# K and V of two blocks of x in seven half-size products for eight, and a first feed-forward block woven from two rounds

**Profile.** One profiled execution on the slowest core, in us unless ns is written; L12 is line 12 of the kernel. 1 busy time (PEld: TensorE's weight loads), 2 busy tenths in 40 slices (PEclk: granted clock), 3 DMA queues, 4 the chain that ended last, 5 costly groups with the idle time before them and its releaser, 6 DMA issues.

```text
span 1402.0 us, 18557 instructions; the slowest of 8 cores (1399.0 to 1402.0 us)
## 1 busy us (share of the span) xinstructions
PE 1366.8 (97%) x6384; PEld 618.6 (44%) x6384; DVE 924.5 (66%) x898; ACT 502.3 (36%) x615; POOL 146.7 (10%) x216
## 2 busy tenths in 40 slices
PE   4999999999999999999999999999999999999997
PEld 1444444444444344544444444444444444444443
DVE  0054789898989834865856947738649559377256
ACT  0010888888888701542022021030130220220333
POOL 5000011000000101541010100100000101001000
PEclk9999999999999999999999999999999999999999
DMA  9970357201111692017464463645554654737534
GB/s 139 174 125 0 69 68 83 39 16 31 20 27 61 105 240 46 1 30 121 71 99 88 78 110 59 111 81 88 92 86 68 103 90 72 112 57 111 85 90 180
DMA packets 34665, 116.60 MB, mean 83 GB/s; under 512 B 3984, under 2 KB 5520, under 8 KB 33424
## 3 DMA queue, kind: packets, MB, share of 16 engines
q0 software_dynamic: 30400, 96.48, 43.8%
q1 hardware_dynamic: 4176, 18.94, 3.7%
HBM read 203.49 MB, written 8.39 MB: 151 GB/s over the span
## 4 chain that ended last, share of the span: by engine, by line
PE 92%; DMA 3%; DVE 2%; issue 2%; ACT 1%; POOL 1%; DVEq 0%; ACTq 0%; POOLq 0%
PE ps L393 24%; PE ps L423 24%; PE ps L247 8%; PE ps L262 7%; PE ps L286 7%; PE ps L312 7%; PE ps L204 4%; PE ps L208 4%; PE ps L448 3%; DMA wb<-w 2%; PE ps L347 1%; DMA wks<-wk 1%; PE ps L271 1%; DVE accD L617 0%; DVE stt L647 0%
## 5 line engine op out<-in xcount | busy, mean ns | idle before, releaser
L487 ACT ACTIVATE P<-ps 128x1024 bf16<-128x1024 f32 x256 | 261.2, 1024 | 37.5 <-PE ps L262 32.0
L746 DVE TENSOR_TENSOR rall<-rall,ps 128x1024 f32<-128x1024 f32 x196 | 238.9, 1219 | 46.4 <-PE ps L423 36.5
L393 PE MATMUL ps<-x,wa 128*128 128x512 f16 x960 | 213.2, 379 | 1.6 <-ACT d L524 1.6
L423 PE MATMUL ps<-wb,d 128*128 128x512 f16 x896 | 207.1, 379 | 0.0
L723 DVE TENSOR_TENSOR tmp<-ps,tmp 128x1024 f32<-128x1024 f32 x45 | 55.0, 1224 | 181.1 <-PE ps L393 181.1
L393 PE MATMUL ps<-xt,wa 128*128 128x512 f16 x720 | 160.3, 379 | 1.1 <-DVE tmp L723 1.1
L423 PE MATMUL ps<-wb,ds 128*128 128x512 f16 x672 | 156.5, 379 | 0.0
L262 PE MATMUL ps<-qr,kv 128*128 128x512 bf16 x512 | 152.1, 379 | 1.9 <-ACT P L487 1.7
L286 PE MATMUL ps<-P,kv 128*128 128x512 bf16 x512 | 152.3, 379 | 0.7 <-ACT P L487 0.7
L247 PE MATMUL ps<-xq,wqs 128*128 128x512 bf16 x512 | 149.8, 379 | 0.0
L537 ACT ACTIVATE tmp<-ps 128x1024 f32<-128x1024 f32 x15 | 15.4, 1024 | 360.9 <-PE ps L393 360.9
(11 more groups left out here) (79 smaller groups left out, 1269.5 us busy)
## 6 DMA issues: line engine op xcount, KB each, us to landing
wa<-w POOLq DMA_DIRECT2D x64, 512.0 KB, 7.9
wb<-w POOLq DMA_DIRECT2D x64, 512.0 KB, 5.9
wqs<-wq POOLq DMA_DIRECT2D x16, 512.0 KB, 6.8
rall<-xn SPq DMA_DIRECT2D x8, 1024.0 KB, 9.5
out<-rall SPq DMA_DIRECT2D x14, 512.0 KB, 2.7
xo<-xT POOLq DMA_DIRECT2D x8, 512.0 KB, 60.1
woA<-wo POOLq DMA_DIRECT2D x16, 256.0 KB, 8.5
woB<-wo POOLq DMA_DIRECT2D x8, 512.0 KB, 20.8
```

The costliest lines, as they stand in the source:

```text
L393: mm = T.matmul(ps[:, a * B:(a + 1) * B], ws0[s][WA[p]][:, a, c, :], X1[OPB[p]][:, c, :], start=first and c == 0, stop=c == 7, skip_group_ ...
L423: mm = T.matmul(ps[:, a * B:(a + 1) * B], DG[OPA[p]][:, c, t % 4 * 128:(t % 4 + 1) * 128], ws1[s][WB[p]][:, c, :], start=first and c == 0, ...
L487: SC.activation(p_tile(t, 0, 2), PT[t % 2].ap(), AF.Exp, scale=SCALE).then_inc(expd, 1)
L746: DV.tensor_tensor(dst, dst, ps_of(p, k).ap().rearrange("p (a c) -> p a c", c=B), ADD).then_inc(f2_add, 1)
```

**Old kernel.**

| what | value |
|---|---|
| time, median of 2 runs | 1404.52 us (1404.23 to 1404.81) |
| time of the profiled execution | 1403.54 us |
| its span, slowest core | 1402.0 us |
| PE busy | 1366.8 us (97%), 6384 matmuls |
| DVE busy | 924.5 us (66%) |
| ACT busy | 502.3 us (36%) |
| chain that ended last | PE 92%, DMA 3%, DVE 2%, issue 2% |
| PE waits in all, largest | 18.0 us for the first weights by DMA |

**Reference program.**

```
Q = x @ W_q;  K = x @ W_k;  V = x @ W_v        # W_q 2048x2048, W_k and W_v 2048x512
Qr = rope(Q);  Kr = rope(tile(K, 4))
att = softmax(Qr @ Kr.T / sqrt(128)) @ tile(V, 4)
x = layernorm(x + att @ W_o)
D = gelu(x.astype(fp16) @ W0.T + bias0)        # W0 8192x2048
x = layernorm(x + (D.astype(fp16) @ W1.T + bias1).astype(fp16))
```

**Patch.**

- x and the weights of Q, K and V are held in fp16 instead of bf16. The count of DMA bytes from HBM and the tile sizes stay.
- K and V of blocks three and four of x (`kv_product`): the rows of the two blocks, the two halves of the inner dimension and the two halves of the four heads form 2x2 quarters; each of K and V is seven products for eight. A product of K is 16 matmuls of 512 columns, a product of V 32 matmuls of 256. ScalarE copies three products of each out, VectorE adds to them.
- VectorE has new sums: of weight quarters (`kv_weight_sum`, three of them between the rope of block one and the K copies of block two), and of x quarters (`xo_sums`).
- The last product of V stands between the Q projections of the first two units.
- In the first feed-forward block round 0 is done in seven products as well, and its products are woven with those of round 1 (`F1_SEQ0`). Two of its weight sums stand within the first layer norm. The tile `b1b` moves by 4 KB, and lies over the last two of the three places for sums of the first slot instead of the first two.

The diff, cut to its core:

```diff
-    xq = at("xq", [128, 2, DC, B], BF16, 0)
-    xo = at("xo", [128, 2, DC, B], BF16, 32)
-    wks = at("wks", [128, DC, GW], BF16, 64)
-    wvs = at("wvs", [128, DC, GW], BF16, 80)
+    xq = at("xq", [128, 2, DC, B], F16, 0)
+    xo = at("xo", [128, 2, DC, B], F16, 32)
+    wks = at("wks", [128, DC, GW], F16, 64)
+    wvs = at("wvs", [128, DC, GW], F16, 80)
...
-    wqs = [at(f"wqs{i}", [128, DC, 128], BF16, 128 + 4 * i) for i in range(3)]
+    wqs = [at(f"wqs{i}", [128, DC, 128], F16, 128 + 4 * i) for i in range(3)]
...
+    XB = {"11": xo[:, 0, 0:8, :], "21": xo[:, 0, 8:16, :], "12": xo[:, 1, 0:8, :], "22": xo[:, 1, 8:16, :]}
+    for i, n in enumerate(("t1", "t2", "t4")):
+        XB[n] = at(f"xo{n}", [128, 8, B], F16, 164 + 8 * i).ap()
+    XB["t3"] = XB["12"]
+    KVS = [at(f"kvs{n}", [128, 8, 256], F16, 188 + 4 * i).ap() for i, n in enumerate((1, 2, 4))]
+    KVW = {}
+    for w, s in (("K", wks), ("V", wvs)):
+        KVW[w] = {"11": s[:, 0:8, 0:256], "12": s[:, 8:16, 0:256], "21": s[:, 0:8, 256:512], "22": s[:, 8:16, 256:512]}
+        KVW[w].update(s1=KVS[0], s2=KVS[1], s3=KVW[w]["21"], s4=KVS[2])
+    kvt = [at(f"kvt{i}", [128, 2 * B], F32, o) for i, o in enumerate((156, 136, 152))]
...
-    b1b = at("b1b", [128, D], F32, 144)
+    b1b = at("b1b", [128, D], F32, 148)
...
+    F1_SEQ0 = ((0, 1), (0, 2), (1, 1), (1, 2), (0, 5), (0, 6), (1, 5), (0, 7), (0, 3), (0, 4),
+               (1, 6), (1, 3), (1, 7), (1, 4))
...
     F2_LAST = F2_PLAIN + 2 * (NT - 1)
+    KV_SEQ = (("K", 1), ("K", 2), ("V", 1), ("V", 2), ("K", 5), ("K", 6), ("V", 5), ("K", 7), ("K", 3), ("K", 4),
+              ("V", 6), ("V", 3), ("V", 7), ("V", 4))
...
-        for b in (2, 3):
-            for j in range(4):
-                e.wait_ge(v_cp, 4 * (b - 1) + j + 1)
-                for dc in range(DC):
-                    if j == 0 and dc % 4 == 0:
-                        e.wait_ge(d_x[b - 1][dc // 4], 16)
-                    mm = v_mul(b, j, dc)
-                mm.then_inc(v_mm, 1)
-            for g in range(G):
-                e.wait_ge(r_cp, 4 * (b - 1) + g + 1)
-                for dc in range(DC):
-                    mm = k_mul(b, g, dc)
-                mm.then_inc(k_mm, 1)
+        def kv_product(w, p):
+            ps = kv_banks(w, p)
+
+            if (w, p) == ("K", 1):
+                e.wait_ge(r_cp, 6)
+            elif (w, p) == ("K", 2):
+                e.wait_ge(v_cp, 6)
+            elif (w, p) == ("V", 1):
+                e.wait_ge(r_cp, 8)
+            elif (w, p) == ("V", 2):
+                e.wait_ge(kv_add, KV_ADDS.index(("K", "11")) + 1)
+            elif (w, p) == ("K", 5):
+                e.wait_ge(v_cp, 8)
+            elif (w, p) == ("V", 5):
+                e.wait_ge(kv_add, KV_ADDS.index(("V", "11")) + 1)
+            elif p == 4:
+                e.wait_ge(kv_add, KV_ADDS.index((w, "22")) + 1)
+            else:
+                e.wait_ge(kv_cp, KV_COPIES.index((w, {6: "a1", 7: "u2", 3: "t5"}[p])) + 1)
+
+            if w == "K" and p in (1, 2):
+                e.wait_ge(d_x[1][2 * p - 2], 16)
+                e.wait_ge(d_x[1][2 * p - 1], 16)
+            if w == "K" and p in SUM_OFB:
+                e.wait_ge(xo_sum, SUM_OFB[p])
+            if w == "K" and p == 3:
+                e.wait_ge(d_x[2][2], 16)
+                e.wait_ge(d_x[2][3], 16)
+            if p in SUM_OF:
+                e.wait_ge(kv_sum, KV_SUMS.index((w, SUM_OF[p])) + 1)
+            A, X = KVW[w][OPA[p]], XB[OPB[p]]
+            if w == "K":
+                for g in range(2):
+                    for c in range(8):
+                        mm = T.matmul(ps[:, g * B:(g + 1) * B], A[:, c, g * 128:(g + 1) * 128], X[:, c, :],
+                                      start=p in (1, 2, 5) and c == 0, stop=c == 7, skip_group_check=True)
+            else:
+                for j in range(4):
+                    for c in range(8):
+                        mm = T.matmul(ps[:, j * 256:(j + 1) * 256], X[:, c, j * 128:(j + 1) * 128], A[:, c, :],
+                                      start=p in (1, 2, 5) and c == 0 and j % 2 == 0, stop=c == 7, skip_group_check=True)
+            mm.then_inc(kv_mm, 1)
 
         def q_proj(u, i0, i1):
             for dc in range(i0, i1):
...
+        for w, p in KV_SEQ[:-1]:
+            kv_product(w, p)
         e.wait_ge(d_wq[0], 16)
-        e.wait_ge(v_cp, KC)
+        e.wait_ge(kv_add, KV_ADDS.index(("K", "12")) + 1)
         q_proj(0, 0, DC)
+        kv_product(*KV_SEQ[-1])
         q_proj(1, 0, DC)
...
         e.wait_ge(consts, 2)
+        e.wait_ge(r_cp, 9)
         qk(0)
+        e.wait_ge(v_cp, 10)
         qk(1)
+        e.wait_ge(kv_add, len(KV_ADDS))
...
 
-        for gi in range(4):
-            hq, i = divmod(gi, 2)
...
-                mm.then_inc(f1_mm, 1)
-            if gi == 0:
-                transposes(NT - 1)
-
...
-        for ns in range(NS):
+        for i, (q, p) in enumerate(F1_SEQ0):
+            if i == len(F1_SEQ0) - 1:
+                f2_product(0, *F2_SEQ[0])
+            f1_product(q, p)
+            if i == 1:
+                transposes(NT - 1)
+        for k, p in F2_SEQ[1:-1]:
+            f2_product(0, k, p)
...
-        for i in range(KC):
...
+        for n, (w, what) in enumerate(KV_COPIES):
+            k, p = {"a1": (0, 1), "u2": (1, 6), "t5": (2, 5)}[what]
+            e.wait_ge(kv_mm, KV_SEQ.index((w, p)) + 1)
+            if w == "V":
+                e.wait_ge(kv_add, KV_ADDS.index(("K", {"a1": "11", "u2": "12", "t5": "22"}[what])) + 1)
+            SC.activation(kvt[k].ap(), kv_banks(w, p).ap(), AF.Copy).then_inc(kv_cp, 1)
...
         q_copy(0)
+        e.wait_ge(kv_mm, len(KV_SEQ))
+        for g in range(2):
+            SC.activation(kv[:, 2 + g, 1, 2 * B:3 * B].rearrange("p (j c) -> p j c", c=128),
+                          PT[1].ap().rearrange("p (j h c) -> p j h c", h=2, c=128)[:, :, g, :],
+                          AF.Copy).then_inc(v_cp, 1)
...
+            if what == "21":
+                e.wait_ge(f1_mm, f1_val(q, 4))
+                gelus(lambda a: PT[q % 2][:, a * B:(a + 1) * B], 1, 0, ns, rd)
+            else:
+                e.wait_ge(f1_add, add_val(q, what))
+                k = {"11": 0, "12": 1, "22": 2}[what]
+                gelus(lambda a: tmp[k][:, a, :], int(what[0]) - 1, int(what[1]) - 1, ns, rd)
+
+        copy(0, "a1")
+        evac(NT - 1)
+        gelu_of(0, "11")
+        copy(1, "a1")
+        gelu_of(1, "11")
+        copy(0, "t5")
+        copy(0, "u2")
+        gelu_of(0, "22")
+        copy(1, "t5")
+        gelu_of(0, "12")
...
+        SUB, ADD = ALU.subtract, ALU.add
+
+        def kv_weight_sum(w, n):
+
+            dst, a, b, op = (("s1", "21", "22", ADD), ("s2", "s1", "11", SUB),
+                             ("s3", "11", "21", SUB), ("s4", "12", "s2", SUB))[n - 1]
+            if w == "V":
+                if n != 3:
+                    e.wait_ge(kv_mm, KV_SEQ.index(("K", {1: 5, 2: 6, 4: 3}[n])) + 1)
+            if n == 3 and w == "K":
+                e.wait_ge(k_mm, 8)
+                e.wait_ge(kv_sum, KV_SUMS.index((w, 1)) + 1)
+            if n in (2, 4):
+                e.wait_ge(kv_sum, KV_SUMS.index((w, n // 2)) + 1)
+            Q4 = KVW[w]
+            DV.tensor_tensor(Q4[dst], Q4[a], Q4[b], op).then_inc(kv_sum, 1)
...
+        def xo_sums(n):
+            dst, a, b = (("t1", "12", "11"), ("t2", "22", "t1"), ("t3", "22", "12"), ("t4", "21", "t2"))[n - 1]
...
+            DV.tensor_tensor(XB[dst], XB[a], XB[b], SUB).then_inc(xo_sum, 1)
+
+        def kv_done(w, what):
+
+            k, p, cp = {"11": (0, 2, "a1"), "22": (2, 7, "t5"), "12": (1, 3, "u2")}[what]
+            e.wait_ge(kv_mm, KV_SEQ.index((w, p)) + 1)
+            e.wait_ge(kv_cp, KV_COPIES.index((w, cp)) + 1)
+            ps = kv_banks(w, p).ap()
+            if w == "K":
+                i = {"11": 8, "22": 10, "12": 12}[what]
+                e.wait_ge(rope, 4 * (i - 2))
+                DV.tensor_tensor(kball[:, i % 4:i % 4 + 2, :], ps.rearrange("p (g c) -> p g c", c=B),
+                                 kvt[k].ap().rearrange("p (g c) -> p g c", c=B), ADD).then_inc(kv_add, 1)
             else:
-                for g in range(G):
-                    e.wait_ge(k_mm, 4 * b + g + 1)
-                    rope_copy(4 * b + g, bank(g))
-                    rope_mul(4 * b + g, kv[:, g, 0, b * B:(b + 1) * B], b * B)
+                g, lo = (int(what[0]) - 1) * 2, (int(what[1]) + 1) * B
+                for h in range(2):
+                    pa = ps.rearrange("p (j h c) -> p j h c", h=2, c=128)[:, :, h, :]
+                    pb = kvt[k].ap().rearrange("p (j h c) -> p j h c", h=2, c=128)[:, :, h, :]
+                    mm = DV.tensor_tensor(kv[:, g + h, 1, lo:lo + B].rearrange("p (j c) -> p j c", c=128), pa, pb, ADD)
+                mm.then_inc(kv_add, 1)
+
+        def rope_pair(i, g, b):
+            for k in range(2):
+                rope_mul(i + k, kv[:, g + k, 0, b * B:(b + 1) * B], b * B)
+
+        for b in range(2):
```

(215 more changed lines are left out.)

62 lines of the change are left out of this document (34 added, 28 removed).

**Estimate beforehand.** It took TensorE to bound the kernel in both changed places. From 1404.5 us, K and V added 1.8 us and the feed-forward start took off 5.4 us: 1401.0 us, range 1394 to 1405.

**After the run.** Change in run time: +0.4%.

The changed kernel took 1406.28 us (median of 43 executions) against 1404.38 us of the kernel before (42 executions): 1.9 us slower. The ratio is 1.004, with a 95% interval of 1.0022 to 1.0059. By it the change costs 1405.81 - 1404.20 = 1.6 us. Even the fastest execution of the changed kernel, 1404.88 us, lies above the median before.

A forecast was written before the change was run, and what follows sets the result against it.

The forecast's parts named there:

- The one way to a slower kernel that I had named: Half-width matmuls 0.02 us above half price (4.5 us) and woven feed-forward adds waiting 1 us longer: 1406.5 us.
- K and V, forecast a loss of 1.8 us: K and V of blocks three and four: 6.9 us of matmuls removed, against 7.2 us idle and 1.5 us after it.
- 7.2 us idle: TensorE before the first K product: starts near 87.5 us instead of going on at 80.28 us.
- I add 1.5 us: First K product: 1.5 us added because after such an idle 4 matmuls took 1.87 us, twice their price.
- Half-width matmuls cost half, as assumed: K and V products: matmuls of half width at half price, so seven products for eight remove 6.9 us.
- the other new sums find VectorE with room: New sums other than the three ahead of block two's K copies: VectorE has room, no time charged.
- The feed-forward start, forecast -5.4: Transposes' end to second f2 product: 655.4 instead of 661.84 us, 6.4 us earlier, less 1 us for load waits.
- The 3.5 us of the 16 matmuls: First feed-forward block: 16 matmuls fewer, saving 3.5 us of TensorE.
- the two seam waits: Waits of 1.62 and 1.10 us at the seam of the feed-forward rounds, claimed to go.
- The 1 us that I had set aside for late weight loads: Feed-forward start: VectorE's sums wait for weight loads ahead of adds that free PSUM, taking 1 us off the gain.

**Why the prediction was wrong.**

I forecast 1401.0 us with a range of 1394 to 1405, a little faster; it was 1406.28 us, slower. The range and the direction both failed, though each mechanism that I named was there. The one way to a slower kernel that I had named, 1406.5 us if half-width matmuls cost more than half, did not come true, so that its figure lies near the measured one is chance.

**The main cause of the outcome.** In the K and V part seven products for eight spare 6.6 us of TensorE, but the first K product waits 8.35 us (mean of the cores) for VectorE to read block two's K out of PSUM, since VectorE first applies the rotary factors to block one, whose sine table lands at 77.2 us on the slowest core, and then makes three weight sums (3.8 us). TensorE then starts at half clock, which costs 2.3 us more. Net 4.0 us lost, against 3.4 us won in the feed-forward start and 0.9 us lost in the norm. It is shown: with these K copies given to ScalarE, and VectorE's weight sums put behind, the idle was 0.90 us, the clock stayed at 1.00, and the kernel took 1398.6 and 1399.8 us where the one before took 1403.8. With the K and V part alone, the kernel was 5.5 us slower than the kernel before; with the feed-forward part alone 1.7 us faster.

**K and V, forecast a loss of 1.8 us, measured 4.0.** I had reckoned that TensorE goes on at 80.28 us, that VectorE reaches the K copies at 82.62 us plus three sums of 1.2 us, and that the first two copies take 1.2 us. The mechanism was right and its sizes were off. "7.2 us idle" was 8.35. Of the 1.2 us, 0.6 is the distance between TensorE's end of block two and VectorE's end of the rope of block one: I read it on one core (2.3 us), but it hangs on two different streams, the inputs and the tables, and was 2.3 to 4.2 us over the cores before and 2.9 us in the mean after. The other 0.6 is that the three sums took 3.8 us and the two copies with the start of TensorE behind them 1.65 us. "I add 1.5 us" for the clock was 2.3: 57.78 us were measured from the first K product to the first score, where 7 x 3.454 + 7 x 3.49 + 6.91 = 55.5 us is the price at full clock. Half-width matmuls cost half, as assumed: 32 of 256 columns take 3.49 us from start to start (102.50 to 105.99 us in the kernel with ScalarE's copies), 0.109 us each against 0.216.

On the clock, the rows of the slowest core say that it was 1.00, 0.86, 0.50, 0.79 and 1.00 in five stretches of 4 us from 80 to 100 us, and TensorE was idle from 81.45 to 89.85 us. The Trainium skill, "TensorE: Matmul & The Clock Gate", section "What's actually happening", says that the slow state is the default and that activity releases it; this trace agrees, as the clock came back only under matmuls (1.00 again in the stretch from 96 us on).

**The norm, forecast 0, measured +0.9.** The step that failed is "the other new sums find VectorE with room", which put the two weight sums inside the first norm at nothing. In the norm stage each row tile runs VectorE's normalised copy, ScalarE's in-place norm (2.1 us), GpSimd's add (4.5 us) and again VectorE's small scale op, which did not end before GpSimd's add ended, in a loop of 8.23 us (the changed kernel, slowest core):

```profile
586.37 4.50 POOL L1033 TENSOR_TENSOR rall<-rall,b1b 128x2048 f32<-128x2048 f32 x1 [3.72 <-ACT rall L589]
...
587.86 3.03 DVE L825 SCALAR_TENSOR_TENSOR nmr<-mv,rstd 128x1 f32<-128x1 f32 x1 [0.86 <-ACT rstd L572]
590.81 1.33 DVE L876 TENSOR_SCALAR xbf<-rall,mv,rstd 128x2048 f16<-128x2048 f32 x1
```

TensorE needs 7.8 us per tile, so VectorE's slack shrinks by 0.43 us a tile, and before it ran out only for the last ones (its idle before the add of each tile went 1.64, 1.21, 0.78, 0.34 us). The two sums of 1.22 us used it up earlier (0.70, 0.27 us, then none): TensorE waited for the copy 6 times instead of 4, at 0.43 us a time. With both sums moved behind the norm the stage took 461.44 us, as before (461.50), instead of 462.42.

**The feed-forward start, forecast -5.4, measured -3.4 us.** The 3.5 us of the 16 matmuls and the two seam waits were real, but I took the gain from the slowest core, where the old stretch was 49.66 us; its mean is 48.90 us, so 0.8 us were never there. Without a wait the woven order takes 12 x 3.454 + 1.73 = 43.2 us, which was the forecast; it took 44.45 at best, since the first difference of x, now asked for earlier, took 3.97 us instead of 2.28 beside GpSimd's add (by my estimate from these rows it would have ended at 624.3 us without that, before TensorE needed it near 624.9 us; no run took the add away). The 1 us that I had set aside for late weight loads was right in the mean (45.49 - 44.45), and up to 2.1 us on single cores.

On that slow difference, the Trainium skill, "SBUF — State Buffer", section "SBUF: two separate sides", says that VectorE with two SBUF inputs and GpSimd share a port pair that one of them holds for a whole instruction while the other waits. The trace agrees: GpSimd's add ended at 619.28 + 4.52 = 623.80 us, and the difference ended at 621.98 + 3.97 = 625.95 us, 2.15 us behind it, about its own length.

**The sum.** Forecast 1.8 + 0 - 5.4 = -3.6; measured 4.0 + 0.9 - 3.4 and 0.4 of later inputs = +1.9. No single step turned the sign: 2.2 us were missing in K and V, 0.9 in the norm, 2.0 in the feed-forward start. Two causes stand behind them: waits of TensorE at seams where VectorE runs in order, priced too low or at nothing, and figures read on the slowest core that the mean of the cores does not have (0.6 us in K and V, 0.8 in the feed-forward start). All of them erred to the side of the change.

**What to carry to other kernels.**

When products are fewer but need sums, first write down VectorE's order at the seam, with every instruction that stands ahead of the one that frees the next PSUM tile; here three sums of 1.2 us stood there, and the products behind them had no use for them for another 17 us. Price a gap on TensorE with the clock that follows it: 8.4 us of idle were 10.6. And read stage lengths as means over all cores, since the slowest core of one execution carries waits that belong to that core alone.

**What the runs showed of the hardware that was not expected.**

- Whether a gap costs the clock is not settled by its length alone: with the tables loaded early, of eight cores that idled 2.6 to 4.1 us, seven paid 1.4 us or more (1.7 us the one with the shortest idle, 2.61 us) and one, idle for 3.64 us, paid nothing. 0.90 us of idle cost nothing on any core.
- Loading the tables on an earlier condition, that all of the first inputs have landed, brought the rope that needs them 6 us forward (71.7 against 77.5 us on the same chip); the sine table took 19.3 us to land in the changed kernel, while the DMA share was at 1.
- A VectorE op on a single column (128x1) (the scale of the norm) took 3.04 us while GpSimd added a 128x2048 fp32 tile, and 0.16 us where no add ran beside it.
